# Window attention and FP4 passes of a two-layer block: masks, weight sums, query scaling and rounding steps moved between engines

## The edit

ScalarE computes relu(threshold - value) of each tile in `near`, in place (`excess`). It is zero where the value is among the 32 largest, so VectorE masks four tiles in one instruction with `is_le 0`. The sums of the weights are no longer taken by the mask instruction: PE multiplies the turned weights with a matrix of ones into another PSUM bank, beside each context product; ScalarE takes 1/sum of it as exp(-ln(sum + 1e-8)), and `gather` multiplies the contexts by it. GpSimd no longer divides the weights, and scales the queries of batches 2 to 7 in place of ScalarE. In the feed-forward network the rounding step of each element comes from ScalarE (the absolute value, scaled, written as bf16) in place of two VectorE passes, the passes of a chunk are split into `scale_mid` and `round_mid`, and all gate and up products are issued ahead of the down products.

```diff
-        w_sum = sb("w_sum", [P, 16])
-        w_inv = sb("w_inv", [P, 16])
+        key_ones = sb("key_ones", [P, BQ])
+        share = packs[2][:, 0:512]
...
+            v.memset(key_ones[:, :], 1.0).then_inc(sem("band_ready"), 1)
...
-                for i in range(16):
-                    o = weight[b % 2][:, i, :]
-                    if i < exact:
-                        v.scalar_tensor_tensor(o, left_all[:, i, :], 0.5 * GONE, o, ALU.is_lt, ALU.mult,
-                                               accum_out=w_sum[:, i:i + 1]).then_inc(sem("tile_summed"), 1)
+                for g in range(4):
+                    if 4 * g < exact:
+                        for i in range(4 * g, 4 * g + 4):
+                            o = weight[b % 2][:, i, :]
+                            v.scalar_tensor_tensor(o, left_all[:, i, :], 0.5 * GONE, o, ALU.is_lt, ALU.mult)\
+                                .then_inc(sem("tile_kept"), 1)
                     else:
-                        v.scalar_tensor_tensor(o, nb[:, i, :], top8[:, i, 7:8], o, ALU.is_ge, ALU.mult,
-                                               accum_out=w_sum[:, i:i + 1]).then_inc(sem("tile_summed"), 1)
-                v.wait_ge(sem("tile_summed"), 16 * (b + 1))
-                chain(v.tensor_scalar(w_sum[:, :], w_sum[:, :], 1e-8, None, ALU.add))
-                if b > 0:
-                    v.wait_ge(sem("weights_ready"), b)
-                v.reciprocal(w_inv[:, :], w_sum[:, :]).then_inc(sem("sums_ready"), 1)
+                        tiles = slice(4 * g, 4 * g + 4)
+                        o = weight[b % 2][:, tiles, :]
+                        v.wait_ge(sem("excess_ready"), 16 * b + 4 * (g + 1) - EXACT)
+                        v.scalar_tensor_tensor(o, nb[:, tiles, :], 0.0, o, ALU.is_le, ALU.mult)\
+                            .then_inc(sem("tile_kept"), 4)
                 window_out(v, chain, b)
...
+        def scale_queries(g, b):
+
+            g.wait_ge(sem("near_made"), 4 * (b - 1))
+            for k in range(NH1):
+                g.tensor_scalar(scaled[:, b % 2, k, :], q_T[:, PAD + b * BATCH:PAD + (b + 1) * BATCH],
+                                hsel_2m[:, k:k + 1], None, ALU.mult).then_inc(sem("queries_scaled"), 1)
...
             for b in range(NBT):
-                nb = weight[b % 2][:, :, :]
-                g.wait_ge(sem("sums_ready"), b + 1)
-                g.tensor_tensor(nb, nb, w_inv[:, :].unsqueeze(2).to_broadcast([P, 16, WK]), ALU.mult)\
-                    .then_inc(sem("weights_ready"), 1)
+                if b + 2 < NBT:
+                    scale_queries(g, b + 2)
                 if b >= 3 and b % 2 == 1:
                     rstd_pool(g, (b - 3) // 2)
...
         def gather(v, chain, b):
 
             v.wait_ge(sem("contexts_made"), 4 * (b + 1))
+            v.wait_ge(sem("share_ready"), b + 1)
+            chain(v.tensor_tensor(share, bank(4 + b % 2), share, ALU.mult))
             if b == 0:
                 v.wait_ge(sem("heb_ready"), 1)
             dst = ctx_T[:, 256 * b:256 * b + 256].rearrange("p (k q) -> p k q", q=BQ)
-            src = bank(4 + b % 2).rearrange("p (k j q) -> p k j q", j=2, q=BQ)
+            src = share.rearrange("p (k j q) -> p k j q", j=2, q=BQ)
...
+            def excess(b):
+
+                for i in range(EXACT if b == 0 else 0, 16):
+                    if i % 4 == 0:
+                        s.wait_ge(sem("top8_ready"), 64 * b + 4 * i + 16)
+                    o = near[:, b % 2, i, :]
+                    s.activation(o, o, ACT.Relu, bias=top8[:, i, 7:8], scale=-1.0).then_inc(sem("excess_ready"), 1)
+
+            excess(0)
             for c in range(NCH):
                 s.wait_ge(sem("heb_made"), c + 1)
                 i = s.activation(ctx_T[:, c * CH:(c + 1) * CH], bank(4 + c), ACT.Copy)
             i.then_inc(sem("heb_ready"), 1)
 
-            def scale_queries(b):
-
-                s.wait_ge(sem("near_made"), 4 * (b - 1))
-                for k in range(NH1):
-                    s.activation(scaled[:, b % 2, k, :], q_T[:, PAD + b * BATCH:PAD + (b + 1) * BATCH], ACT.Copy,
-                                 scale=hsel_2m[:, k:k + 1]).then_inc(sem("queries_scaled"), 1)
-
             for b in range(NBT):
-                if b + 2 < NBT:
-                    scale_queries(b + 2)
+                if b > 0:
+                    excess(b)
                 for g in range(4):
                     k = 4 * b + g
                     s.wait_ge(sem("weights_turned"), k + 1)
                     if k >= 2:
                         s.wait_ge(sem("contexts_made"), k - 1)
                     s.activation(w_T[0:WK, k % 2, :], bank(2 + k % 2)[0:WK, :], ACT.Copy).then_inc(sem("w_T_ready"), 1)
+                s.wait_ge(sem("contexts_made"), 4 * (b + 1))
+                if b > 0:
+                    s.wait_ge(sem("contexts_used"), 2 * b)
+                s.activation(share, bank(TOTAL_BANK), ACT.Ln, bias=eps8[:, :]).then_inc(sem("totals_read"), 1)
+                s.wait_ge(sem("totals_read"), b + 1)
+                s.activation(share, share, ACT.Exp, scale=-1.0).then_inc(sem("share_ready"), 1)
...
             def turn_weights(k):
 
+                pe.wait_ge(sem("tile_kept"), 4 * (k + 1))
                 if k >= 2:
                     pe.wait_ge(sem("w_T_ready"), k - 1)
                 for i in range(4):
...
 
                 b, g = k // 4, k % 4
                 pe.wait_ge(sem("w_T_ready"), k + 1)
+                if g == 0 and b > 0:
+                    pe.wait_ge(sem("totals_read"), b)
                 for bl in range(2):
                     for p in range(4):
                         at = (2 * bl + p // 2) * P + (p % 2) * 64
-                        m = pe.matmul(bank(4 + b % 2, 64, (2 * g + bl) * 64)[32 * p:32 * p + 32, :],
-                                      v_win[0:WK, 2 * k + bl, 32 * p:32 * p + 32], w_T[0:WK, k % 2, at:at + 64],
+                        out, mine = slice(32 * p, 32 * p + 32), w_T[0:WK, k % 2, at:at + 64]
+                        pe.matmul(bank(4 + b % 2, 64, (2 * g + bl) * 64)[out, :], v_win[0:WK, 2 * k + bl, out], mine,
+                                  start=True, stop=True)
+                        m = pe.matmul(bank(TOTAL_BANK, 64, (2 * g + bl) * 64)[out, :], key_ones[0:WK, :], mine,
                                       start=True, stop=True)
                 m.then_inc(sem("contexts_made"), 1)
...
-                pe.wait_ge(sem("weights_ready"), b + 1)
...
+        def scale_mid(v, chain, c):
+
+            m = mid[:, FQ * c:FQ * (c + 1), :].rearrange("p t f -> p (t f)")
+            m3 = m.rearrange("p (b k) -> p b k", k=FB)
+            a, s, r = amax[:, 0:MID_BLOCKS], scl[:, c % 2, 0:MID_BLOCKS], inv[:, 0:MID_BLOCKS]
+            v.wait_ge(sem("gate_up_copied"), FQ * (c + 1))
+            chain(v.tensor_tensor(m, m, up[:, c % 2, :], ALU.mult))
+            chain(v.tensor_reduce(a, m3, AX.X, ALU.max, apply_absolute_value=True))
+            chain(v.tensor_scalar(s, a, -1.0 / 6.0, -1e-12, ALU.mult, ALU.min))
+            chain(v.reciprocal(r, s))
+            chain(v.tensor_scalar(r, r, 2.0 ** -22 - 1.0, None, ALU.mult))
+            v.tensor_tensor(m3, m3, r.unsqueeze(2).to_broadcast([P, MID_BLOCKS, FB]), ALU.mult)\
+                .then_inc(sem("mid_passes"), 1)
+
+        def round_mid(v, chain, c):
+
+            m = mid[:, FQ * c:FQ * (c + 1), :].rearrange("p t f -> p (t f)")
+            m3 = m.rearrange("p (b k) -> p b k", k=FB)
+            t, s = grid_step[:, c % 2, :], scl[:, c % 2, 0:MID_BLOCKS]
+            v.wait_ge(sem("steps_ready"), c + 1)
+            chain(v.scalar_tensor_tensor(m, t, FINEST * GRID, m, ALU.max, ALU.add))
+            chain(v.scalar_tensor_tensor(m, t, FINEST * GRID, m, ALU.max, ALU.subtract))
+            v.tensor_tensor(m3, m3, s.unsqueeze(2).to_broadcast([P, MID_BLOCKS, FB]), ALU.mult)\
+                .then_inc(sem("mid_passes"), 1)
+            v.wait_ge(sem("mid_passes"), MID_ROUNDED[c])
+
+        def steps_scalar(s, c):
+
+            m = mid[:, FQ * c:FQ * (c + 1), :].rearrange("p t f -> p (t f)")
+            s.wait_ge(sem("mid_passes"), MID_SCALED[c])
+            s.activation(grid_step[:, c % 2, :], m, ACT.Abs, scale=GRID).then_inc(sem("steps_ready"), 1)
...
         def fp4_vector(v, chain):
             fp4_input(v, chain, NCH - 1)
-            for c in range(NCH):
-                m = mid[:, FQ * c:FQ * (c + 1), :].rearrange("p t f -> p (t f)")
-                v.wait_ge(sem("gate_up_copied"), FQ * (c + 1))
-                chain(v.tensor_tensor(m, m, up[:, c % 2, :], ALU.mult))
-                quantise(v, chain, m, m, tmp[:, :], (amax, scl, inv)).then_inc(sem("mid_quantised"), 1)
-                v.wait_ge(sem("mid_quantised"), c + 1)
+            scale_mid(v, chain, 0)
+            for c in range(NCH):
+                if c + 1 < NCH:
+                    scale_mid(v, chain, c + 1)
+                round_mid(v, chain, c)
                 if c > 0:
                     add_out(v, chain, c - 1)
...
```

(61 more changed lines are left out.)

## What the kernel has to compute

```python
# window attention, per head
dist = jnp.sqrt(wsq.sum(-1) + 1e-08)
dist = jnp.where(mask[None], dist, jnp.inf)
neg, loc = jax.lax.top_k(-dist, k_act)
topd = -neg
...
infl = jnp.exp(-topd)
infl = infl / (infl.sum(-1, keepdims=True) + 1e-08)
nv = v_h[batch_ix, topi]
context = jnp.einsum('btk,btkd->btd', infl, nv)
...
# feed-forward network
scale = jnp.max(jnp.abs(xb), axis=-1, keepdims=True) / 6.0
scale = jnp.maximum(scale, jnp.float32(1e-12))
xn = xb / scale
idx = jnp.searchsorted(_MID, jnp.abs(xn))
q = _GRID[idx] * jnp.sign(xn) * scale
...
gate = fp4_linear(x, w_gate)
y = fp4_linear(x, w_up)
h = jax.nn.silu(gate) * y
return fp4_linear(h, w_down)
```

## Where the time went without the edit

| | before |
|---|---|
| time, median of 3 runs | 1126.94 us (1122.53 to 1127.81) |
| the profiled execution's own time | 1124.86 us |
| its span in the profile | 1123.2 us |
| PE busy | 823.0 us (73%) |
| VectorE (DVE) busy | 821.9 us (73%) |
| ScalarE (ACT) busy | 675.6 us (60%) |
| GpSimd (POOL) busy | 255.2 us (23%) |
| granted TensorE clock, mean | 0.873 |

### Profiler output for the unedited kernel

How to read it: one execution, slowest core, us unless ns; L and a number is a source line. 1 busy time by engine, 2 the same in 40 slices (tenths; PEclk the granted TensorE clock), 3 DMA queues, 4 the chain that set the end, 5 groups by cost and what they waited for, 6 DMA issues and landing times. The chain is left out here.

```text
span 1123.2 us, 16950 instructions
## 1 busy us (share of the span) xinstructions
PE 823.0 (73%) x5899; PEld 398.2 (35%) x5899; DVE 821.9 (73%) x2744; ACT 675.6 (60%) x1052; POOL 255.2 (23%) x159
## 2 busy tenths in 40 slices
PE   2755676677776778888899999997786666662585
PEld 1212232233322222222222225565564454541364
DVE  6789999998988644443223324534998999999896
ACT  7584545558475488889999983233666555540331
POOL 3135967666772000000000000001040010101000
PEclk7876998989899799989999999998887776775886
DMA  3000000000022614102000000000000000000000
GB/s 113 0 1 0 0 1 0 1 1 0 1 60 57 119 47 73 17 13 77 1 1 1 2 1 1 1 1 2 2 2 2 2 2 2 2 1 1 0 10 29
DMA packets 14283, 18.12 MB, mean 16 GB/s; under 512 B 1136, under 2 KB 13040, under 8 KB 13936
## 3 DMA queue, kind: packets, MB, share of 16 engines
q1 hardware_dynamic: 14192, 16.97, 6.3%
HBM read 12.47 MB, written 4.49 MB: 15 GB/s over the span
## 5 line engine op out<-in xcount | busy, mean ns | idle before, releaser
L1216 ACT ACTIVATE arena<-ps 128x1024 f32<-128x1024 f32 (+3 forms) x320 | 261.9, 920 | 49.6 <-PE ps L1278 33.3
L771 POOL TENSOR_TENSOR arena<-arena 128x1024 f32<-128x1024 f32 x64 | 152.0, 2375 | 79.5 <-DVE arena L459 58.7
L459 DVE TENSOR_TENSOR_SCAN arena<-ps,arena 128x512 f32<-128x512 f32 x128 | 155.0, 1252 | 5.8 <-ACT ps L550 5.5
L715 PE MATMUL ps<-arena,pack 128*128 128x512 f32 x256 | 133.3, 646 | 2.5 <-DVE arena L466 2.5
L1253 PE MATMUL ps<-arena 51*128 51x512 bf16 (+3 forms) x576 | 93.2, 361 | 25.2 <-ACT arena L1216 20.2
L550 ACT ACTIVATE ps<-arena 128x512 f32<-128x512 f32 x128 | 86.6, 689 | 36.9 <-DVE arena L459 36.6
L702 PE MATMUL ps<-arena 96*128 96x512 bf16 x128 | 42.7, 417 | 87.6 <-DVE arena L466 75.9
L1062 DVE TENSOR_TENSOR arena<-arena 128x256 f32<-128x256 f32 x128 | 51.6, 423 | 74.6 <-ACT arena L1216 73.1
L1278 PE MATMUL ps<-arena 128*32 128x512 f32 (+3 forms) x768 | 87.0, 525 | 5.8 <-DVE arena L1062 4.9
L536 ACT ACTIVATE arena<-ps 128x512 f32<-128x512 f32 x64 | 38.2, 597 | 73.2 <-PE ps L702 73.2
L466 DVE TENSOR_TENSOR arena<-arena,ps 128x1024 f32<-128x1024 f32 x64 | 78.2, 1222 | 3.7 <-PE ps L715 1.5
(11 more groups left out here) (330 smaller groups left out, 1626.3 us busy)
## 6 DMA issues: line engine op xcount, KB each, us to landing
arena<-k_parts_dram SPq DMA_DIRECT2D x48, 64.0 KB
arena<-q_parts_dram SPq DMA_DIRECT2D x36, 64.0 KB
pack<-in_pack_dram SPq DMA_DIRECT2D x1, 1600.0 KB, 16.8
q_parts_dram<-pack SPq DMA_DIRECT2D x4, 384.0 KB, 2.6
k_parts_dram<-pack SPq DMA_DIRECT2D x4, 384.0 KB, 3.4
pack<-in_pack_dram SPq DMA_DIRECT2D x1, 1238.5 KB, 6.2
out_dram<-x SPq DMA_DIRECT2D x4, 256.0 KB, 2.3
pack<-in_pack_dram SPq DMA_DIRECT2D x1, 833.5 KB, 4.4
```

Source lines behind the costliest of these rows:

```text
L459: v.tensor_tensor_scan(states[:, it % 2, hf, :], bank(DECAY_BANK + hf), inflow[:, it % 2, hf * TC:(hf + 1) * TC], first, ALU.mult, ALU.add ...
L715: i = pe.matmul(bank(SUM_BANK + hf), ident, read[:, it % 2, hf * TC:(hf + 1) * TC], start=False, stop=n == NST - 1)
L771: g.tensor_tensor(inflow[:, it % 2, :].rearrange("p (a t) -> p a t", a=2), du[:, :, c * TC:(c + 1) * TC], b_wide[:, it % 2, :].unsqueeze(1 ...
L1216: s.activation(probs[:, k % 4, :, q0:CH], b[:, :, q0:CH], ACT.Exp, scale=HD ** -0.5)\
```

## On the chip

The edit cost 0.53% of the run time.

| | before | after |
|---|---|---|
| time, median of 20 runs | 1126.99 us (1122.53 to 1133.11) | 1132.74 us (1130.08 to 1135.22) |
| ratio to before | | 1.0053, 95% interval 1.0040 to 1.0066 |
| the profiled execution's own time | 1124.86 us | 1134.49 us |
| its span | 1123.2 us | 1132.9 us |

What follows compares the result with a forecast made beforehand. VectorE bounded the window attention before; changed, it would wait for ScalarE, whose loop with PE takes about 30 us a batch. +29 - 7.2 (FP4) - 0.3 (behind the window stage) = about +21 us on 1126.9: 1147 us, range 1132 to 1158.

Steps and rivals of the forecast that it cites:

- Step 1: Window attention start: VectorE waits for ScalarE, some 20 us behind; batch 0's masks end about 16 us later, batch 1's 25 us.
- Step 2: Window attention steady state: the loop of ScalarE and PE takes about 30 us a batch, against 26.7 us before.
- +29 us: Window attention: the masks of the last batch end some 29 us later.
- the scaling that leaves: ScalarE's loop in window attention: eight scaling instructions of 256 elements a batch go, saving 3.3 us.
- the Relus that come: ScalarE's loop in window attention: 16 small Relus a batch are added, about 4.2 us.
- the 2.4 us for PE's products with the ones: PE in the window attention loop: 64 more products a batch, pipelined, add 2.4 us at some 0.04 us each.
- Step 3: ScalarE in window attention: Ln, Exp and their table loads hide mostly behind the next distances; no size given.
- Step 4: FP4 stage: two 0.89 us passes fall out of each of four chunks, saving 7.2 us, ScalarE's steps ahead of need.
- The strongest way to the other side: Window attention: ScalarE keeps pace, VectorE stays the bound, saving some 20 us; with FP4 about 1100 us; faster given 0.07.

## Afterwards

### Why the forecast had the mechanism right and the size wrong

**What set the measured outcome.** The forecast was 1147 us (range 1132 to 1158) and the time 1132.74. Two effects nearly cancel. By the medians the window attention became 16.6 us slower and the FP4 stage 11 us faster (15.2 and 9.2 us by the ratios to before): with the FP4 part alone the kernel took 1116.12 us, with both parts 1132.74, before 1126.99. The window part lost because VectorE's masks now wait for Relus that stand in ScalarE's list behind the closeness (exp of the negative distance) of the next batch. Moving each batch's Relus ahead of that closeness (from batch 1 on ahead of the next batch's distance copies too), with no other change, brought the changed kernel from 1132.74 to 1122.49 us. That order is the main cause of the window part's loss: 10.3 of 16.6 us by the medians, about 8 between two traces of the same granted clock. The time lies in the forecast's range by 0.7 us, at its lower end, and the change of 5.75 us is little more than a quarter of the forecast 20; that it is in the range confirms no term of the sum.

**Step 1, where the binding wait goes: right.** The forecast said that VectorE would be held to ScalarE's pace, which was some 20 us behind it in the kernel before, and put the end of batch 0's masks at 843 us and of batch 1's at 874. They ended at 845.2 and 875.8 us, in an execution whose stages ahead of the window attention took 3.3 us longer. What counts is the second of them: with the first batch's Relus issued early the first wait of 15.8 us vanished, batch 1's wait rose from 8.5 to 23.4 us and the time was 1133.77 us, no less.

**Step 2, the pace of the loop of ScalarE and PE: this step failed, by a mis-sized term.** The forecast gave this loop 30 us a batch and so added 4 us more between batch 1 and batch 7, for +29 us. The loop took 27.9 us on average (closeness ended at 870.8 us in batch 2 and at 1010.4 in batch 7, 139.6 us for five batches). VectorE's masks ended 26.2 to 28.3 us apart in four batches and 30.9 in the two that its own work bounded, and from batch 1 to batch 7 they gained 6.6 us: +16.8 us at batch 7, not +29. The terms for the scaling that leaves (3.3 us) and the Relus that come (4.3 us measured, 4.2 forecast) were right; 26.7 us of before less 3.3 and plus 4.3 make 27.7 us, all but the measured loop. The term that failed is the 2.4 us for PE's products with the ones, which sum the weights. The stretch that holds them, from ScalarE's first copy of turned weights to its first copy of the next distances, took 9.7 us before and 9.9 after on average over six batches: 0.2 us in place of 2.4.

Here is why, in the batch shown. Each fence has PE's first product of the contexts (turned weights times values), the first instruction of the next distances and that of their second group; first before, then changed (with PE's turning of weights ahead as its first line), then with the products with the ones issued twice:

```profile
870.06 0.65 PE L1963 MATMUL ps<-pack,arena 96*32 96x64 f32 x16 [9.33 <-ACT pack L1862]
...
874.62 0.50 PE L1919 MATMUL ps<-bandb,identb 128*128 128x384 bf16 x1
...
878.70 0.34 PE L1919 MATMUL ps<-bandb,identb 128*128 128x384 bf16 x1
```

```profile
872.65 2.12 PE L1970 MATMUL ps<-pack,arena 128*96 128x128 f32 x8 [8.43 <-DVE arena L1715]
875.62 0.47 PE L1983 MATMUL ps<-pack,arena 96*32 96x64 f32 x8 [0.85 <-ACT pack L1872]
...
881.62 0.50 PE L1935 MATMUL ps<-bandb,identb 128*128 128x384 bf16 x1
...
884.34 0.34 PE L1935 MATMUL ps<-bandb,identb 128*128 128x384 bf16 x1
```

```profile
874.25 0.42 PE L1983 MATMUL ps<-pack,arena 96*32 96x64 f32 x2 [0.85 <-ACT pack L1872]
...
882.86 0.34 PE L1935 MATMUL ps<-bandb,identb 128*128 128x384 bf16 x1
...
885.23 0.34 PE L1935 MATMUL ps<-bandb,identb 128*128 128x384 bf16 x1
```

And the granted clock of the first two kernels there (columns: stretch, its length, busy us, granted clock as a share of full speed, DMA share, GB/s):

```profile
870.00:874.60 4.60, 4.44 (x72) 0.50 0.02 5
874.60:884.20 9.60, 9.60 (x168) 0.81 0.01 2
```

```profile
873.00:882.00 9.00, 8.15 (x146) 0.50 0.01 2
882.00:892.00 10.00, 9.51 (x212) 0.98 0.01 3
```

In both, the contexts run at half of full speed, 1.2 GHz, after PE stood idle 8 to 9 us. From the first copy of turned weights to the first distance they took 5.2 us before and 6.6 us after: the products with the ones added 1.4 us and not 2.4. Before, the first group of the next distances fell into the slow time too and took 4.1 us (874.6 to 878.7). After, PE had turned weights right ahead of the contexts, the contexts were longer, and the first group behind them ran at nearly full speed: 2.7 us (881.6 to 884.3). The 1.4 us won there offset the 1.4 us lost, which the forecast did not foresee. How much of the gain is due to the products and how much to the turning that now stands right ahead of the contexts is not shown, as no run leaves the products out.

With the products issued twice the kernel took 1145.68 us, 12.9 us more. That does not confirm 2.4 us for the first set. The contexts of this batch grew to 9.2 us, so the second set cost 2.6 us where the first cost 1.4, and the distances behind them won 0.35 us more. Why a second product into the same place costs more than the first is open.

**Step 3, Ln and Exp hidden behind the next distances: right, by a hair.** ScalarE's 1/sum by Ln, Exp and their table loads took 4.0 us and the first copy of distances followed within 0.1 us (883.78 + 0.63 to 884.48 us); PE had them made at 884.4. The forecast of two table loads rested on the kernel before, where Ln and Exp each had one; after, each of the 8 batches shows a load of 1283 ns ahead of Ln and one ahead of Exp. The Trainium skill, "ScalarE: Activation LUTs", section "Table sets: the hidden batching unit", lists a set that holds exp and ln both, so that ln then exp takes one load; this trace disagrees, with two, and the trace decides. The Trainium skill, "ScalarE: Activation LUTs", section "What ACT_TABLE_LOAD costs", gives 1283 ns and a drain of 1380 ns; the trace agrees with the 1283 ns and shows no drain that adds to them (a copy ends at 853.17 us, the load starts at 853.19, Ln at 854.53):

```profile
852.58 0.59 ACT L1872 ACTIVATE pack<-ps 96x512 f32<-96x512 f32 x1 [1.46 <-PE ps L1970]
853.19 1.28 ACT L1876 ACT_TABLE_LOAD   x1
854.53 0.69 ACT L1876 ACTIVATE pack<-ps,eps 128x512 f32<-128x512 f32 x1
```

**Step 4, the FP4 stage: right in kind, too small by a third.** 7.2 us were forecast from two passes of 0.89 us in four chunks. The stage became 10.4 us shorter. The passes gave 7.4 us by their spacing, and the split of a chunk's work about 0.7 us: the next pass starts 1.54 us behind the last one of a half and not 1.66, and it works on another chunk. The rest is the tail: from the last pass of chunk 3 to the end of the last addition 8.7 us passed before and 6.4 after. The last products of the changed kernel (first fence below) run at full speed, 2.4 GHz, as PE had chunk 2's products right ahead of them; before (second fence) PE had stood idle 7.0 us ahead of its last products:

```profile
1123.00:1129.30 6.30, 5.28 (x42) 1.00 0.14 43
```

```profile
1111.00:1118.90 7.90, 7.16 (x36) 0.61 0.11 33
```

**The strongest way to the other side** was that VectorE would stay the bound and the time fall to about 1100 us. Its savings on VectorE are real (25 us of busy time less), but VectorE spent 39.8 us waiting for ScalarE's Relus in the window stage. In the two stretches that VectorE still bounded, to batches 5 and 7, it did gain: 30.9 us each in place of 34.3.

### What to carry to other kernels

When work of an engine that sets the end is handed to one that runs behind it, look first for how far behind it runs and where in its list the new instruction stands: a lag that cost nothing becomes a wait. Then order the list by who is waited for, not by batch number; here that alone was worth 8 to 10 us with the same work. And price more work of PE together with what the granted clock does to the instructions behind it: with a first set of products the stretch that holds them grew by 0.2 us a batch, with the next by 2.1 us, and the kernel by 12.9. A change of two parts with opposite effects is best run one part at a time: here the smaller part alone was the better kernel by 16.6 us.

### What the runs showed of the hardware

- The granted clock offset added work of PE once and not twice: contexts of 6.6 us in place of 5.2, and behind them a first group of distances of 2.7 us in place of 4.1; with the products issued twice, contexts of 9.2 us and a first group of 2.4.
- GpSimd and VectorE block each other in some pairs only. Before, VectorE's product of two SBUF operands took 2.52 us beside GpSimd's division of the weights (876.33 to 879.09 us), and 0.69 us where GpSimd stood still:

```profile
876.33 2.76 POOL L1760 TENSOR_TENSOR pack<-pack,w_inv 128x1536 f32<-128x1536 f32 x1 [23.87 <-DVE w_inv L1715]
...
877.11 2.52 DVE L1730 TENSOR_TENSOR hn<-hn,arena 128x512 f32<-128x512 f32 x1
```

  MAX8 kept its 0.22 us beside GpSimd's products of 2048 elements at 813.9 us. The Trainium skill, "SBUF — State Buffer", section "Who interferes with whom", says that a VectorE instruction with two SBUF inputs and a GpSimd one that reads SBUF exclude each other, while one with a single SBUF input is not touched; both rows agree. After the change the product takes 0.69 us.
- Scaling queries cost ScalarE 0.41 us an instruction of 256 elements by spacing and GpSimd 0.90 us (7.22 us for eight); on GpSimd it stayed off the path, as no engine waited for it.
